# Six value products issued between the eight turns of a half, ahead of the scores

**Trace summary.** How to read it: one execution, slowest core, us unless ns; L and a number is a source line. 1 busy time by engine, 2 the same in 40 slices (tenths; PEclk the granted TensorE clock), 3 DMA queues, 4 the chain that set the end, 5 groups by cost and what they waited for, 6 DMA issues and landing times. The chain is left out here.

```text
span 1398.6 us, 28169 instructions
## 1 busy us (share of the span) xinstructions
PE 1231.4 (88%) x9719; PEld 1065.7 (76%) x9719; DVE 958.5 (69%) x2083; ACT 751.0 (54%) x1143; POOL 702.6 (50%) x800
## 2 busy tenths in 40 slices
PE   5999999999999999999999999999985199999800
PEld 4788888888788888888888888888884188888700
DVE  3576787878787877878787878778774245455456
ACT  2666656565756666565656566665642133333225
POOL 3233363637354453635363644536354357777766
PEclk7999999999999999999999999999988599999955
DMA  3750300000000000000000000000000223333368
GB/s 81 311 210 21 136 24 14 30 5 30 13 23 17 24 15 20 23 13 30 5 30 13 23 15 26 15 20 23 0 24 10 67 61 91 94 94 86 112 204 250
DMA packets 74218, 80.57 MB, mean 58 GB/s; under 512 B 15954, under 2 KB 58467, under 8 KB 74176
## 3 DMA queue, kind: packets, MB, share of 16 engines
q1 hardware_dynamic: 64960, 63.08, 14.4%
q0 software_dynamic: 9216, 16.94, 3.7%
HBM read 35.64 MB, written 46.43 MB: 59 GB/s over the span
## 5 line engine op out<-in xcount | busy, mean ns | idle before, releaser
L513 POOL TENSOR_TENSOR P<-P,rec 128x968 f32<-128x968 f32 x128 | 231.1, 1805 | 317.6 <-DVE rec L897 317.4
L1207 PE MATMUL ps_scores<-ctxT,A 98*128 98x121 f32 x2048 | 256.3, 277 | 6.5 <-DVE shifted L888 5.6
L1207 PEld LDWEIGHTS ps_scores<-ctxT,A 98*128 98x128 f32 x2048 | 241.5, 193 | 12.4 <-DVE shifted L888 9.1
L885 DVE TENSOR_REDUCE top<-ps_scores 128x8 f32<-128x968 f32 x128 | 148.0, 1156 | 105.0 <-PE ps_scores L1207 103.3
L574 POOL DMA_INDIRECT result_rows<-A x160 | 156.9, 981 | 71.3 <-issue 67.3
L519 POOL DMA_INDIRECT routed_rows<-routed,slot x128 | 128.9, 1007 | 120.5 <-DVE slot L938 80.0
L659 ACT ACTIVATE P<-shifted,rn 128x968 f32<-128x968 f32 x128 | 141.0, 1101 | 84.1 <-DVE shifted L888 82.3
L895 DVE TENSOR_REDUCE total<-P 128x8 f32<-128x968 f32 x128 | 147.9, 1156 | 27.0 <-ACT P L659 24.0
L1094 PE MATMUL ps_turned<-ident,P 128*121 128x128 f32 x1024 | 147.4, 288 | 21.6 <-POOL P L513 21.3
L1094 PEld LDWEIGHTS ps_turned<-ident,P 128*121 128x121 f32 x1024 | 122.6, 186 | 42.4 <-POOL P L513 24.9
L888 DVE TENSOR_TENSOR shifted<-ps_scores,top 128x968 f32<-128x968 f32 x128 | 149.3, 1166 | 5.5
(11 more groups left out here) (209 smaller groups left out, 2349.1 us busy)
## 6 DMA issues: line engine op xcount, KB each, us to landing
routed_rows<-unused SPq DMA_DIRECT2D x20, 520.0 KB, 6.2
A<-routed_rows SPq DMA_DIRECT2D x40, 260.0 KB, 2.7
result_rows<-zeros SPq DMA_DIRECT2D x16, 512.0 KB, 6.1
A<-result_rows SPq DMA_DIRECT2D x16, 512.0 KB, 5.8
x_raw<-in_x_dram SPq DMA_DIRECT2D x16, 256.0 KB, 2.8
tokens_x<-routed SPq DMA_DIRECT2D x16, 256.0 KB, 2.3
P<-tokens_x SPq DMA_DIRECT2D x16, 256.0 KB, 4.5
out_dram<-P SPq DMA_DIRECT2D x16, 256.0 KB, 4.0
```

Source lines behind the costliest of these rows:

```text
L513: pool.tensor_tensor(part, part, rec[half][:].unsqueeze(2).broadcast_to([T, HH, KEYS]), ALU.mult).then_inc(s["probs_normed"], 1)
L885: chain.link(v.tensor_reduce(top[:], scores, AX_X, ALU.max))
L1207: last = mm(ps_s[:, i // HB, KEYS * (i % HB):KEYS * (i % HB + 1)], A[:CA, HH * half + i, k, :], ctxT[:, k, :], start=True, stop=True)
```

**Old kernel.**

| what | value |
|---|---|
| time, median of 3 | 1394.04 us |
| span of the profiled execution | 1398.6 us |
| PE busy | 1231.4 us (88%) |
| DVE / ACT / POOL busy | 958.5 / 751.0 / 702.6 us |
| PE idle ahead of the turns, 100 to 1000 us | 17.3 us behind POOL P, 13 times |
| PE idle ahead of the scores, 100 to 1000 us | 4.0 us behind DVE shifted, 13 times |
| PE idle ahead of value products, 100 to 1000 us | 0.0 us |
| granted PE clock, nearly every slice up to three quarters of the span | 9 tenths or more |

**Computes.**

```python
    q = layer_norm(x, g_norm) @ Wq
    k, v = jnp.split(context @ Wkv, 2, axis=-1)
    ...
    k = jnp.concatenate([nk, k], axis=2)      # one null key ahead: 121 keys
    v = jnp.concatenate([nv, v], axis=2)
    sim = jnp.einsum('bhid,bhjd->bhij', q, k)
    attn = jax.nn.softmax(sim, axis=-1)
    out = jnp.einsum('bhij,bhjd->bhid', attn, v)
    out = out.transpose(0, 2, 1, 3).reshape(b, -1, INNER) @ Wout
    return layer_norm(out, g_out)
```

**Modification.** The value products of a sequence move from behind the scores of half 0 to between the eight turns that stand ahead of these scores: one turn, the wait for OT_kept, then turn, value product, turn, value product and so on, and the last turn. The wait for OT_kept moves with them. Their number and operands stay as they are. Where there is no sequence before (the very first turn), the products stay behind the scores.

```diff
+            def turn_prob(par, half, i):
+                last = turn(ps_t[:KEYS, i // HB, T * (i % HB):T * (i % HB + 1)], P[par][:, HH * half + i, :])
+                if i == HH - 1:
+                    last.then_inc(s["PT_done"], 1)
...
+            def value_part(k, n):
+
+                j, part = n // 3, n % 3
+                ctx = ctxT_lo if part == 1 else ctxT_hi
+                wv = wv_lo if part == 2 else wv_hi
+                last = mm(ps_v[:KEYS, j, :], ctx[:, k, :], wv[:, BANK * j:BANK * (j + 1)], start=(part == 0), stop=(part == 2))
+                if n == 5:
+                    last.then_inc(s["v_done"], 1)
...
-                        turn_probs((k + 1) % 2, 0)
+                        if c:
+                            turn_prob((k + 1) % 2, 0, 0)
+                            if k == 0:
+                                pe.wait_ge(s["ctxT_split"], g + 1)
+                            wait(pe, s["OT_kept"], cnt - 2)
+                            for i in range(6):
+                                turn_prob((k + 1) % 2, 0, i + 1)
+                                value_part(k, i)
+                            turn_prob((k + 1) % 2, 0, HH - 1)
+                        else:
+                            turn_probs((k + 1) % 2, 0)
...
                     if p or q:
                         wait(pe, s["OT_kept"], cnt - 2)
 
-                    if c:
-                        for j in range(2):
-                            last = mm3(ps_v[:KEYS, j, :], (ctxT_hi[:, k, :], ctxT_lo[:, k, :]),
-                                       (wv_hi[:, BANK * j:BANK * (j + 1)], wv_lo[:, BANK * j:BANK * (j + 1)]))
-                        last.then_inc(s["v_done"], 1)
+                    if c and not p:
+                        for n in range(6):
+                            value_part(k, n)
```

More of the change, by code:

```diff
@@ L1210, in score @@
                     last.then_inc(s["scores_done"], 1)
+            def turn_prob(par, half, i):
+                last = turn(ps_t[:KEYS, i // HB, T * (i % HB):T * (i % HB + 1)], P[par][:, HH * half + i, :])
+                if i == HH - 1:
+                    last.then_inc(s["PT_done"], 1)
             def turn_probs(par, half):
                 for i in range(HH):
-                    last = turn(ps_t[:KEYS, i // HB, T * (i % HB):T * (i % HB + 1)], P[par][:, HH * half + i, :])
-                last.then_inc(s["PT_done"], 1)
+                    turn_prob(par, half, i)
+            def value_part(k, n):
[5 more added lines that the diff above has]
+                    last.then_inc(s["v_done"], 1)
             def weigh(par, half, first, end):
```

**Predicted.** PE, issuing nearly without a gap, was taken to bound the kernel. Stalls of 6.7 us, less some 1.2 swallowed, plus 2 for DVE's queue: about 7.5 us a group, times 16, 120 us; forecast 1515 us, range 1475 to 1555.

**After the run.** Slower: a run takes 9.3% more time than it did.

The changed kernel takes 1525.58 us, the median of four runs (1524.15 to 1526.98), against 1395.87 us for the kernel before on the same chip: 1.0931 times the time before, 95% interval 1.0912 to 1.0951, or 129.7 us more. An execution that ran more than 1.5% above the fastest one of its kernel is left out of the times and ratios.

The account below looks back on a forecast made before the run.

Parts of the forecast that it names:

- Where PE was bound: In the groups PE issues nearly without a gap, idling only some 22 us in 14 groups between 100 and 1000 us.
- The size of the stalls: PE stands behind the first turn until OT is kept: 1.3, 2.9 and 2.5 us in turns 1 to 3, 6.7 a group.
- What is swallowed: Some 1.2 us a group of the new stalls is taken up where PE now waits for POOL.
- Later scores push VectorE's queue: Scores of half 0 ending 1.4 us later relative to the rest push DVE's queue: 2 us a group added.
- Nothing for hidden loads of weights: Interleaving may hide weight loads behind long products, but a product's own load stands open: counted nothing, at most 25 us.
- The way to the other side: Waits shift so OT is kept in time and only hidden loads remain: 1375 us; faster by over 0.3% had chance 0.05.

**Why the prediction was right.**

A group is four sequences, handled in four stages called turns 0 to 3. OT is the buffer into which ScalarE copies the weighed values out of PSUM; the value products overwrite that PSUM, so they wait for the copy. To keep the words apart, the turning of probabilities is called a transpose here.

**The main cause** of the 129.7 us is that the wait for ScalarE's copy of OT came to stand behind one transpose in place of behind eight transposes and eight scores. The copy stands in ScalarE's order behind an exponential that waits for VectorE. With the copy put ahead of that exponential, the changed kernel took 1433.3 us, 36.6 us above the kernel before in place of 129.7, while the same reordering of the kernel before was worth nothing (ratio 0.9999). With the wait alone moved, the kernel before took 1549.1 us.

**Where PE was bound.** The prediction said that PE works nearly without a gap and that nothing hides a new stall. Right: over 13 groups a group grew from 64.3 to 72.5 us on average, 8.3 us each, which is 107 of the 126 us between the profiled spans.

**The size of the stalls.** Forecast were 1.3, 2.9 and 2.5 us in turns 1, 2 and 3 of a group, 6.7 us together, from the time at which OT was kept before. From the first transpose's start to the second's, less the 0.13 us that a transpose takes, they were 1.24, 2.37 and 2.63 us, 6.2 us together. The middle one was forecast too large. Counted from the start of turn 1's last scores, VectorE began their maximum 0.3 us sooner than before (the residual ahead of it, 1.89 us long beside GpSimd's division in the kernel before, took 0.31 us without it), and PE came to turn 2's first transpose 0.3 us later.

**What is swallowed.** Forecast was that PE's wait for GpSimd would take up 1.2 us a group. Right: it fell from 17.3 us to 0.5 us between 100 and 1000 us, some 1.2 us a group.

**Later scores push VectorE's queue: 2 us a group.** The mechanism was right, and its size, for which the prediction gave no source, too large. VectorE reads the ranks of the expert routing behind the shifted scores of half 0, and PE waits for that read ahead of a transpose of raw inputs. Since the scores now end after the value products, PE idles 1.1 us there once a group. With OT's copy first, the changed kernel lay 36.6 us above the kernel before, and 19.9 us once that read was also put ahead of the scores' maximum; a group fell from 66.5 to 65.2 us. The other new waits of the changed kernel are short, 0.2 us each.

**A term that was missing: the clock.** The prediction counted stalls only. Behind 16 of the 26 stalls of turns 2 and 3 in 13 groups (2.1 to 2.4 us of idle PE each) the granted clock fell. Behind one of turn 3 it was 0.50 over 3 us:

```profile
447.50:450.50 3.00, 3.00 (x12) 2.58 (x12) 1.05 (x8) 0.00 (x0) 2.81 (x3) 0.50 0.28 82
```

There a product with its transpose took 0.64 us in place of 0.34. A group with one drop lasted 72.1 us, one with two 73.7 us. With the first transpose repeated in these stalls, which adds work and shortens no wait, the clock stayed at 1.00 and a group lasted 70.6 us. So a drop costs about 1.6 us, and they make 2.0 us a group on average; over 16 groups that is 32 us, and the kernel with the filled stalls took 1496.4 us, 31 us less (by differences to the kernel before). The Trainium skill (TensorE: Matmul & The Clock Gate, section "What's actually happening") names just these two levels, 1.2 GHz for an idle and 2.4 GHz for a busy engine; the rows of this case agree with the levels, 0.50 and 1.00.

So the sum of 7.5 us a group met the measured 8.3 us in part by luck: the middle stall and VectorE's share were each some half a microsecond too large, and the clock, 2.0 us, was left out.

**Nothing for hidden loads of weights.** Right: eight transposes and six products take 2.40 us mixed (from the first transpose's start to the first score's), 0.97 + 1.47 = 2.44 us apart before, and 2.34 us with the products kept ahead of the scores but behind the eight transposes. So the mixing by itself brought nothing.

**The way to the other side.** The prediction gave 1375 us if OT were kept in time and only hidden loads were left. OT wasn't in time; and with its copy first, when PE idled at most 0.4 us behind it, the changed kernel was still 36.6 us above the kernel before.

**What is shared out.** Of 129.7 us, 93.1 hang on OT's late copy (of these about 31 are the clock, by the filled stall), 16.7 on the read of the ranks, and 19.9 stay with both undone. In that last kernel PE still stands 0.6, 0.6 and 0.4 us behind OT in turns 1 to 3 of a group (from the first transpose's start to the second's, less 0.13 us), 1.7 us of which some is made up by shorter waits for GpSimd (10.3 us against 17.3 between 100 and 1000 us). A group lasts 65.2 us against 64.3. That this is the rest is read from the trace; no run takes it apart.

**What to carry to other kernels.**

A wait is free only as long as the work ahead of it lasts; before work is moved up with its wait, read when the awaited copy ends, in the order of the engine that makes it, and not when its input is ready. Where an in-order engine has a ready copy behind an instruction that still waits, that order costs nothing until someone needs the copy early. Count a stall of PE twice: its length, and what the clock may lose behind it. And look at more than one round of a loop: which of two stalls was followed by slow work changed here from group to group.

**What the runs showed of the hardware.**

The clock fell after stretches of idle PE that were short, and not after all of them alike. In 13 groups of the changed kernel it fell behind nine of the stretches in turn 2 (2.13 us, one of 2.31 us), behind seven of those of 2.39 us in turn 3, and behind none of about 1.0 us in turn 1. A stretch of one and the same length was followed by a granted clock of 0.66 over the next 5 us in one group and by 1.00 in another. With the wait alone moved, two idle stretches of 2.31 us in one group were followed by 0.88 over 13.8 us and by 0.58 over 12.3 us in the longest of five executions, and that kernel lost 23 us more than the changed one by medians and differences to the kernel before, though it had no wait for the ranks. With the products unmixed, in the longest of four executions, a stretch of 1.54 us was followed by products of 0.63 us in one turn, and one of 1.55 us in the next by none. What decides isn't shown by these runs. Useless work in the stall was cheaper than idleness: 28 more transposes a group, and 31 us less in all.
